# Graph attention over rows of 8192: the last row quarter is masked by an edge product on TensorE instead of an early exponential and a mask on VectorE

### Which function is being tuned?

```python
def _L0_gnn_ref(x, adj, h):                     # N = 8192, F = 128
    return 0.9 * (adj @ x) + 0.1 * h

def _L1_gnn_ref(X, A, W, b, a_s, a_r):
    H = X @ W.T + b
    s = H @ a_s
    r = H @ a_r
    e = jax.nn.leaky_relu(A * s + A * r.T, negative_slope=0.2)
    masked = jnp.where(A > 0, e, -9e15)
    att = jax.nn.softmax(masked, axis=1)
    return att @ H

x = _layernorm(x + _L0_gnn_ref(x, adj, L0_gnn_h), axis=-1)
x = _layernorm(x + _L1_gnn_ref(x, adj, L1_gnn_W, L1_gnn_b, L1_gnn_a_s, L1_gnn_a_r), axis=-1)
```

### Which lines change?

`PLAIN` goes. The quarter that was plain (the fourth) is now the one whose `edge` ACT makes (`SIGNED`), and the third quarter's `edge` is made on DVE as in the first two. Every quota's turn has the product of `edge` and `shift` on PE, and every move to `pt` is an exponential. The early exponential on ACT, the mask on DVE, the two small operations behind the bias and their semaphores are gone; `edge` grows by a quarter. The loads of the fourth quarter wait for the sign and the logits instead of the mask.

```diff
-    PLAIN = CHUNKS - 1
-    SIGNED = PLAIN - 1
+    SIGNED = CHUNKS - 1
...
-            edge = [sb(f"edge{i}", [P, PLAIN * CW], BF16, L1) for i in range(2)]
+            edge = [sb(f"edge{i}", [P, CHUNKS * CW], BF16, L1) for i in range(2)]
...
-                        if c == PLAIN:
-                            sp.wait_ge(plain_done, i)
-                        else:
-                            read = sp.to_reg((i - 1) * CHUNKS + c + 1)
...
+                        read = sp.to_reg((i - 1) * CHUNKS + c + 1)
+                        if c == SIGNED:
+                            sp.wait_ge(sign_done, i)
+                        if isinstance(i, int) and c < SIGNED:
+                            sp.wait_ge(edges_done, c + 1)
+                        sp.wait_ge(logits_done, read)
...
-                    if q // QPC == PLAIN:
-                        act.copy(pt[:, q % 2], quota_ps[:, q % 2]).then_inc(exp_done, 1)
-                    else:
-                        act.activation(pt[:, q % 2], quota_ps[:, q % 2], ACT.Exp).then_inc(exp_done, 1)
+                    act.activation(pt[:, q % 2], quota_ps[:, q % 2], ACT.Exp).then_inc(exp_done, 1)
...
-                def plain(i, e):
-                    act.wait_ge(bias_done, i + 1)
-                    act.activation(t[e][:, chunk(PLAIN)], t[e][:, chunk(PLAIN)], ACT.Exp,
-                                   bias=shift_bias[:, e:e + 1]).then_inc(plain_exp, 1)
...
-                            if q == 0:
-                                plain(i, e)
...
-                    dve.tensor_scalar(shift_col[:, e:e + 1], highest, -MASKED_BY, None, ALU.mult)\
-                        .then_inc(col_done, 1)
-                    dve.wait_ge(col_done, i + 1)
-                    dve.tensor_scalar(shift_bias[:, e:e + 1], shift_col[:, e:e + 1], 1.0 / MASKED_BY, None,
-                                      ALU.mult).then_inc(bias_done, 1)
-
-                def mask(i, e):
-                    dve.wait_ge(plain_exp, i + 1)
-                    dve.scalar_tensor_tensor(out=t[e][:, chunk(PLAIN)], in0=chunk_slot[:, PLAIN], scalar=0.0,
-                                             in1=t[e][:, chunk(PLAIN)], op0=ALU.is_gt, op1=ALU.mult)\
-                        .then_inc(plain_done, 1)
...
-                            finish(mask)
...
-                    leaky(dve, i, e, PLAIN)
                     logits(dve, i, e, SIGNED)
-                    logits(dve, i, e, PLAIN)
...
-                    if q == PLAIN * QPC:
-                        pe.wait_ge(plain_done, i + 1)
...
-                        if q // QPC == PLAIN:
-                            last = pe.transpose(to, t[e][:, col:col + P], ident[:, :])
-                            continue
                         pe.matmul(to, t[e][:, col:col + P], ident[:, :], is_transpose=True, start=True, stop=False)
                         last = pe.matmul(to, edge[e][:, col:col + P], shift[:, e, :], start=False, stop=True)
```

More of the change, by code:

```diff
@@ L648, in gnn_kernel @@
         shift_done = sem("shift_done")
[L649 to L652, removed]
         exp_done = sem("exp_done")
@@ L673, in gnn_kernel @@
             shift = sb("shift", [P, 2, P], BF16, L1)
-            shift_col = sb("shift_col", [P, 2], BF16, L1)
-            shift_bias = sb("shift_bias", [P, 2], F32, L1)
             rden = sb("rden", [P, 2], F32, L1)
@@ L880, in finish @@
                     def finish(stage):
-                        if stage is mask:
-                            mask(i, e)
-                        elif not is_first(i):
+                        if not is_first(i):
                             stage(i - 1, 1 - e)
                     if is_last(i):
-                        for stage in (mask, *rows):
+                        for stage in rows:
                             finish(stage)
```

### What did one profiled run look like?

The page is one execution under the profiler, slowest core; times in us unless marked ns, Lnnn a source line. Parts: engine busy times, 40 slices in busy tenths (PEclk is TensorE's granted clock), DMA queues, the critical chain, the costliest instruction groups (busy, mean ns, idle before and its releaser), DMA issues.

```text
span 2934.8 us, 59319 instructions
## 1 busy us (share of the span) xinstructions
PE 2661.2 (91%) x21061; PEld 2411.9 (82%) x21061; DVE 2498.0 (85%) x3141; ACT 2019.8 (69%) x2115; POOL 568.1 (19%) x440
## 2 busy tenths in 40 slices
PE   6898989787989888869999999999999999999999
PEld 5677767676767666759999999999999999999998
DVE  6787878676878778789998999999999999999995
ACT  4555545454545545568888888888888888888885
POOL 0000000000000000013332233333223333322332
PEclk9999999899989999979999999999999999999999
DMA  9999999898999989944444444444444444444441
GB/s 242 234 245 227 240 209 249 202 226 204 252 227 232 236 198 240 239 164 179 179 173 165 157 163 176 178 172 171 176 161 161 170 179 178 172 170 165 167 165 72
DMA packets 367017, 566.14 MB, mean 193 GB/s; under 512 B 17424, under 2 KB 255120, under 8 KB 333968
## 3 DMA queue, kind: packets, MB, share of 16 engines
q1 hardware_dynamic: 358800, 541.19, 64.8%
q0 software_dynamic: 7936, 20.98, 2.2%
HBM read 553.72 MB, written 8.39 MB: 192 GB/s over the span
## 4 chain that ended last, share of the span: by engine, by line
PE 54%; issue 1%; ACT 0%; DVE 0%; POOL 0%; ACTq 0%; DVEq 0%; POOLq 0%
PE ps L921 32%; PE ps L911 12%; PE ps L912 6%; PE ps L909 4%; ACT pt L759 0%; DVE t L214 0%; DVE t L207 0%; DVE edge L806 0%; POOL o L743 0%; POOL out_x L746 0%; POOL rstd L740 0%; ACTq L180 0%; DVE y L836 0%; DVE st L841 0%; DVE shift L812 0%
## 5 line engine op out<-in xcount | busy, mean ns | idle before, releaser
L921 PE MATMUL ps<-Haug,pt 128*128 128x129 f32 x8192 | 1020.8, 277 | 23.3 <-ACT pt L759 23.3
L921 PEld LDWEIGHTS ps<-Haug,pt 128*128 128x128 f32 x8192 | 955.9, 191 | 30.9 <-ACT pt L759 26.4
L207 DVE SCALAR_TENSOR_TENSOR t<-r_wide,sr_cols,t 128x2048 f32<-128x2048 f32 x256 | 594.3, 2338 | 19.8 <-ACT t L201 10.0
L911 PE MATMUL ps<-ident,t 128*128 128x128 f32 x3072 | 569.0, 279 | 45.2 <-issue 31.4
L581 PE MATMUL ps<-ah,xh 128*128 128x512 f32 x1024 | 470.9, 460 | 93.3 <-DVE al L474 76.9
L388 ACT CAST ah<-ps 128x512 fp32r<-128x512 f32 x576 | 337.2, 586 | 313.6 <-PE ps L569 247.4
L912 PE MATMUL ps<-shift,edge 128*128 128x128 bf16 x3072 | 547.5, 220 | 0.0
L759 ACT ACTIVATE pt<-ps 128x1024 f32<-128x1024 f32 x384 | 393.7, 1025 | 187.4 <-PE ps L912 187.4
L201 ACT ACTIVATE t<-r_wide,leak_cols 128x2048 f32<-128x2048 f32 x256 | 512.4, 2003 | 1.1 <-PEq L221 1.1
L911 PEld LDWEIGHTS ps<-ident,t 128*128 128x128 f32 x3072 | 433.3, 141 | 81.2 <-issue 34.0
L214 DVE CUSTOM_DVE_ANT_0 t<-a_ring,t,high 128x2048 f32<-128x2048 f32 x192 | 450.1, 2344 | 11.1 <-DVE high L214 11.1
(11 more groups left out here) (73 smaller groups left out, 2402.5 us busy)
## 6 DMA issues: line engine op xcount, KB each, us to landing
a_ring<-in_adj SPq DMA_DIRECT2D x400, 1024.0 KB, 6.2
a_ring<-in_adj SPq DMA_DIRECT2D x448, 256.0 KB, 8.4
xg<-in_x POOLq DMA_DIRECT2D x16, 256.0 KB, 5.8
hg<-in_L_gnn_h POOLq DMA_DIRECT2D x16, 256.0 KB, 9.0
x_scratch<-x POOLq DMA_DIRECT2D x16, 256.0 KB, 8.1
x1r<-x_scratch POOLq DMA_DIRECT2D x64, 64.0 KB, 4.0
out_x<-o POOLq DMA_DIRECT2D x64, 64.0 KB, 3.8
Haug<-in_x SPq DMA_DIRECT2D x9, 256.0 KB, 6.6
```

Source lines behind the costliest of these rows:

```text
L207: dve.scalar_tensor_tensor(out=t[e][:, chunk(c)], in0=r_wide[:, chunk(c)], scalar=sr_cols[:, bass.ds(i, 1), 0], in1=t[e][:, chunk(c)], op0 ...
L911: pe.matmul(to, t[e][:, col:col + P], ident[:, :], is_transpose=True, start=True, stop=False)
L921: last = pe.matmul(ps[:, OUT + e, 0:HC], pt[:, q % 2, n * P:(n + 1) * P], Haug[:, blk, :], start=(blk == 0), stop=(blk == NB - 1))
```

### What were the times without the change?

| what | before |
|---|---|
| median of 3 runs | 2940.88 us (2930.7 to 2945.61) |
| span of the profiled execution (its own time) | 2934.8 us |
| PE busy, whole span | 2661.2 us (91%) |
| DVE busy, whole span | 2498.0 us (85%) |
| ACT busy, whole span | 2019.8 us (69%) |
| 1500 to 2000 us: PE, DVE, ACT busy | 479.60, 464.01, 411.92 us |
| 1500 to 2000 us: granted TensorE clock, DMA share | 1.00, 0.47 |

### Did it help?

The edit cost 1.4% of the run time.

| what | before | after |
|---|---|---|
| median of 4 runs each | 2935.79 us (2925.59 to 2945.61) | 2978.56 us (2965.55 to 2998.65) |
| ratio after to before, 95% interval | | 1.0141 (1.0077 to 1.0204) |
| span of the profiled execution | 2934.8 us | 2997.2 us |
| first row maximum ready (`shift`) to the end of the span | 1644.0 us | 1682.2 us |
| starts of successive loop passes (four tiles), mean | 102.66 us | 104.87 us |

The profiled execution after is the slowest of its four, and 24 us of its span lie ahead of the attention (the first `shift` stands at 1314.9 us instead of 1290.9), in a stage that the change leaves alone but for one edge operation.

The account below looks back on a forecast made before the run. The prediction took PE's own queue to bound the 64 attention tiles: 2941 + 70 = 3011 us, less a few us of PE's second wait in a loop pass, gave 3008 us, with a range from 2988 to 3020 us.

Parts of the forecast that it names:

- PE as the bound, and 0.55 us for a quota's product: Attention tiles: PE sets the pace; the edge product adds 0.55 us to two quotas, 1.10 us a tile, 70 us in all.
- What DVE and ACT lose buys nothing: Beside PE's path in attention: DVE loses about 1.4 us a tile net, ACT one exponential; neither shortens PE's queue.
- the second I expect to stay mostly as well, since ACT isn't busy then: PE's idle time once a loop pass, put down to ACT, 21.5 us in 13 times: mostly stays, a few us off.
- The strongest way to the other side: Both PE waits per loop pass close as ACT and DVE are freer: 62 us back, 2949 us; chance of the same 0.03.

Follow-up runs that it names:

- run 30: Both kernels, before and after the change, with 30 tiles in a pass of the loop instead of 4: 2889.52 us before, 2955.15 us after.

### Why was the prediction right in its direction and wrong in its size?

The main cause of the outcome: PE sets the pace of the attention stage, and the edge product on the two quotas that went without it adds 1.09 us to each of 64 tiles, 70 us; of these about 30 us come back at the 14 jumps back of the hardware loop (a pass of it is four tiles), because a jump costs the kernel before 4.46 us (a pass of 102.66 us less four tiles of 24.55) and the kernel after 2.31 us (104.87 less four of 25.64). With both kernels rebuilt to run 30 tiles in a pass, so that one jump is left, the change costs 65.6 us (2889.52 to 2955.15 us); with four tiles in a pass it cost 43 us (2935.79 to 2978.56 us, ratio 1.0141, interval 1.0077 to 1.0204), and 38 us in the attention stage of the profiled executions.

**PE as the bound, and 0.55 us for a quota's product: right.** Turn to turn a quota takes 3.21 us with the product and took 2.66 us without. Free of jumps a tile takes 25.64 us after and 24.55 us before; 1.10 us was forecast.

**What DVE and ACT lose buys nothing: right.** DVE lost the mask of 2.29 us and gained an edge operation of 1.23 us, ACT lost an exponential of 2 us a tile, and both wait longer for PE: between 1500 and 2900 us ACT 360 us instead of 241, and DVE 171 us for the denominators, a wait that the kernel before didn't show.

**The step that failed: "the second I expect to stay mostly as well, since ACT isn't busy then".** It was about PE's idle time at the head of a loop pass, 2.25 us that the profile called issue, ahead of the first turn, and a second wait of 1.65 us, at the first multiply, that it put down to ACT. The prediction took 3 us off for the second wait and nothing for the first. The second wait went entirely, and the first fell from 2.25 to 1.83 us: (2.25 + 1.65 - 1.83) x 14 jumps = 29 us. The reason given was only partly right and pointed the other way: ACT did work inside the second wait (an exponential from 2061.13 to 2062.15 us), but not on what PE needed, which it had finished 6 us before the multiply began. A wait put down to work that has long been done is a wait for something else, and here that was the loading of instructions. With 64 more PE instructions ahead of the loop in the kernel before, and nothing of ACT or DVE touched, the wait was gone; with 512 it was there; with 192 in the kernel after it came back. The instruction queue moved 10 packets of 16 KB a pass in the kernel before and 9 with the move by 64, 10 in the kernel after and 11 with the move by 192. The change itself had moved the head of the loop by 64 instructions and, with 128 more in the loop's body (2089 PE instructions in the trace of a pass instead of 1961), its end by 192.

The Trainium skill (Runtime: NRT & Kernel Launch, Instruction fetch mechanics) says that an engine's instructions are refilled in 16 KiB blocks of 256, and that a taken branch to a block that isn't at hand waits for a DMA. The traces agree as far as they go: the instruction queue moves packets of 16 KB, and one starts 2.5 us ahead of each of the 14 restarts after a jump in the kernel before, 2.5 to 3.0 us ahead in the kernel after.

**What came back wasn't only that wait.** In the kernel before, moved by 64 instructions so that the second wait was gone, the time stayed about the same (2937.95 us, ratio 0.9964, interval 0.9927 to 1.0001): at every jump the granted clock fell to 0.50 for 3.4 us, from about 1 us behind the restart on, and the first multiply took up to 3.65 us instead of 2.0. In the kernel after the clock stayed at 1.00 at 12 of 14 jumps. So its cheap jump is two things at once: no second wait, by the place of the code, and a clock that mostly holds. Why it holds isn't settled. PE's wait there is shorter, 1.83 us against 2.36 us in the moved kernel, but within the kernel after the jumps with a fall and those without have waits that overlap, and no run changed that wait alone.

That ACT and DVE have less to do doesn't suffice for the cheap jump: with the same work on them, the kernel after moved by 192 instructions has the fall at all 14 jumps, and moved by 384 at two. Nor is the place of the head enough: the kernel before moved by 64 has its head where the kernel after has it, but its body is shorter and its end stands elsewhere. No run gave the kernel before both, and at its four places a jump cost it 4.2 to 6.1 us, never as little as 2.31.

**The strongest way to the other side, as the prediction had it, was half true in size and wrong in cause.** It let both waits close "because ACT and DVE are freer" and put 16 times 3.9 = 62 us on it. The loop jumps back 14 times, not 16, so the sum should have been 55 us, and the time it leads to 2956 us instead of 2949. About half of that came, by luck of where the code came to stand as far as the runs tell; freer engines alone don't bring it. By the same luck it could have gone the other way: the kernel after, moved by 192 instructions that do no work, took 3061.12 us, 1.0383 of the kernel before where it had been 1.0141.

So the change has no single price. The tiles cost 70 us; in the layouts that were run the place of the code made of it anything from 30 us given back, in the kernel as it was timed, to 45 us on top, in the kernel after with its code moved by 192 instructions (3061.12 us against 2946.21 us of the kernel before beside it, less the 70).

### What carries over to other kernels?

Where the instruction queue moves packets again in every pass of a hardware loop, as here, read the cost of the jump as a row of its own: time from one pass to the next, less the tiles between. Any edit that adds or removes instructions ahead of the loop or in it can change that cost by microseconds a pass (here, in the kernel after, from 2.3 to 7.6, the latter a pass of 110.18 us less four tiles of 25.64), so a change is compared with the jumps thinned out as well: 30 tiles in a pass instead of four also made the kernel before 2% faster. A wait whose named engine has long been done with what is needed is checked against the instruction queue's packets, their times and their number in a pass, before it is counted as one that stays.

### What did the runs show of the hardware that was not expected?

- Two instruction fetches at once held PE as long as two in turn: with the kernel before moved by 128 instructions two 16 KB packets started 4.2 and 4.1 us ahead of the restart, and PE waited 3.9 us once, instead of 2.25 and 1.65 us. Two packets at once came again in the kernel after moved by 192 instructions (4.2 and 3.9 us ahead, a first wait of 3.0 us). Counted from the kernel before, the loop's end stands 128 instructions further on in the one and 384 in the other. In the other layouts with four tiles in a pass (0, 64, 192, 512 and 576 further on) no two packets start together at the jump, so the pair goes with the place of the code. That one of the two packets is the next block behind the loop, already asked for, is a reading that no run tested.
- The granted clock fell to 0.50 after a wait of 2.4 us in one layout (the kernel before moved by 64 instructions), at all 14 jumps, and stayed at 1.00 in the kernel before, with waits of 2.25 and 1.65 us close together, at 13 of 14. Taking a wait away gave nothing where the clock then fell.
- GpSimd's last operation on a tile, of 128x128, took 2.34 us as a median before and 6.05 us after, with nothing changed in it, and 2.34 and 6.04 us with 30 tiles in a pass, so the jumps aren't the reason. The last one, ahead of the end, takes 0.8 us in both, so it costs no time here; its cause wasn't tried.
